# When background norm steps, stores and chained reads are put into the queues of a fused attention and gated feed-forward kernel

## The chip, the cores and the metric

The kernel runs on all 8 cores of one Trainium2 chip, each core with its own share of the batch and no exchange between cores. The metric is device microseconds of the slowest core, as the median of several executions. One further execution was taken by the hardware profiler; all rows below are of its slowest core, core 4.

## What is computed

The input x is 32 sequences of 2048 rows of 1024 float32; a core has 4 sequences, that is 64 row tiles of 128 rows. Norm means a layer norm without scale and shift.

```
y   = x + norm(attention(norm(x)))        # 16 heads of 64, q, k, v and output projections with biases
out = y + norm(ffn(norm(y)))              # silu(gate) * up, hidden 3072, int weights times 1/127
```

Weights and activations that go into TensorE are bf16, sums are f32. The three norms used below are LN1 (of x, ahead of q, k, v), the norm of the attention output with the first sum, followed by LN3 (of y, ahead of gate and up), and the final norm with the second sum.

## The kernel before, in words

The program is written as five instruction lists, one per engine, each worked through strictly in the order in which Python put the instructions (`Queues`, lines 38 to 90). An instruction waits for the semaphores it names, and everything behind it in the same list waits too. All loads and stores of the steady state are issued by SyncE (SP), also in that order; weight casts go by GpSimd's queue.

**Blocks and phases.** A block is 512 rows; there are 16. The schedule has a prologue (k, v, q projections of blocks 0 to 3), then 16 phases, then a tail. Phase b computes the attention of block b in 64 steps: each step has 4 score matmuls (`qk_step`, line 801), two exponentials of 128x1024 on ScalarE (line 806), and the products with v and with ones (`pv_step`, lines 827 and 837). A step is split into two gaps, so a phase has 128 gaps, and each gap may take a chunk of other work from `place`. A chunk is 8 matmuls into one PSUM bank and its evacuation, or 8 transposes. In phases 0 to 15 the chunks share two banks (6 and 7) in turn, so a chunk can start only when the chunk two before it has been evacuated.

**What lies in a phase.** From phase 2 on: gaps 0 to 19 hold output projections (o) of block b-1 and down projections (d) of block b-2; gaps 20 to 79 ("rest") hold 12 more pieces of d, then for b below 12 the 8 k, 8 v and 8 q chunks of block b+4, with four LN3 transposes (t3) of block b-1 spread among them, the last one at the end; gaps 80 to 127 hold the 48 gate and up chunks (gu) of block b-1, one a gap, and up to phase 10 four LN1 transposes (t1) of block b+5 at gaps 94, 95, 111 and 126. Phases 0 and 1 have no or fewer d, o and gu chunks. In phases 12 to 15 there are no projections, and rest and gu together are spread over gaps 20 to 127.

**Evacuations.** k and q go from PSUM to a staging tile kst (3 slots) on ScalarE (line 471) and from there to DRAM; v goes on VectorE to vst (2 slots, line 501). Gate: tanh on ScalarE (line 669), then a multiply on VectorE (line 671) which frees the bank; up: a multiply on VectorE (line 677). o goes on VectorE (line 630), d on ScalarE (line 755), t3 on VectorE (line 420), t1 on ScalarE (line 418).

**Background tasks.** The norms are Python generators in a list `bg`: `ln1_task` (line 378: statistics, then apply), `lno_task` (line 566: statistics, sum with x and a store of y, statistics, apply, reload), `fin_task` (line 704) and `norm` of one head pair (line 862: a first yield that does nothing, four reciprocals of 0.92 us, one multiply). `pump(n)` (line 287) takes n steps: it pops the first task, does one step and puts the task back in second place. A step that finds its task blocked (`yield 0`) uses up its turn, so with two blocked tasks in front the third is never reached. `ensure` runs a task to its end at once. In the main loop pump comes after the chunk of the gap, two steps a gap with a few exceptions.

**Reads that are chained.** LN1 has two xin slots: when tile t is applied, the load of tile t+2 is put into SP's list at once (`xin_load`, line 369). The third and fourth tile of a block (t4 of 2 and 3) call `ensure` on the task two before. LN1 of block b+5 starts at gap 76 and from phase 0 on has one slot of normalised rows (lnb), which the transposes of a t1 chunk release. `xr_load` (line 556) is the same for x and y in the second norm. `kv_load` (line 780) loads k, q, v of a head pair every 16 gaps (at gap 16k+14) and waits for the latest stores of all kst and vst slots.

Of the kernel before, what the change touches and what calls it, by code (L numbers as in the profile page):

```python
# [98 lines left out]
def build_program(nseq=NSEQ):  # L99
# [38 lines left out]
    kst = sb("kst", [128, 3 * 512], BF16)  # L138
    vst = sb("vst", [128, 2 * 512], BF16)
# [238 lines left out]
    def ln1_task(blk, t4):  # L378
        n = 4 * blk + t4
        if t4 >= 2:  # L380
            ensure(ln1_tasks[blk][t4 - 2])
        sl, xs = xin_place(n)
        k, t = stats(xs, [xin_tok[n]])
# [64 lines left out]
    def kq_chunk(kind, blk, oc):  # L448
        key = (kind, blk, oc // 2)

        def go():
# [15 lines left out]
            sl = kst_n["n"] % 3  # L467
# [3 lines left out]
            te = q.act(lambda e: e.activation(dst, bank(b), AF.Identity, bias=bias),  # L471
                       [tp, kst_tok[sl], t_bk, t_bq])
# [6 lines left out]
            kst_tok[sl] = q.dma(lambda e: e.dma_start(out=d, in_=dst), s_kst[sl], [te])  # L479
        return Chunk(go, [key])  # L480

    def v_chunk(blk, n, t4):
        keys = [("v", blk, 2 * n), ("v", blk, 2 * n + 1)]

        def go():
            b = next_bank()
            fm = ln1_fm[blk]
            for di in range(8):
# [9 lines left out]
            sl = vst_n["n"] % 2  # L498
# [9 lines left out]
            vst_tok[sl] = q.dma(lambda e: e.dma_start(  # L508
                out=d, in_=dst.rearrange("p (j c) -> p j c", c=128)), s_vst[sl], [te])
# [56 lines left out]
    def lno_task(blk, t4):  # L566
        n = 4 * blk + t4
        sl = n % 2
        if t4 >= 2:
            ensure(lno_tasks[(blk, t4 - 2)])  # L570
# [4 lines left out]
        mr = mrk[:, n % 16:n % 16 + 1]  # L575
        tl = xr_tok[n]
# [10 lines left out]
        ts = q.dma(lambda e: e.dma_start(out=X1D[row:row + 128, :], in_=xs), s_x1s[sl], [t])  # L587
        x1_stored[(blk, t4)] = ts
# [311 lines left out]
    for b in range(nblk):  # L900
# [24 lines left out]
        else:  # L925
# [197 lines left out]
```

How the kernel before makes its waits and increments, by code:

```python
            def body(eng):  # L73
                held = {}
                for fn, toks, sem, amt in steps:
                    for s, v in toks:
                        if held.get(s.name, 0) < v:
                            eng.wait_ge(s.handle, v)
                            held[s.name] = v
                    inst = fn(eng)
                    if sem is not None:
                        inst.then_inc(sem.handle, amt)
```

## Time and profile before

| | us |
|---|---|
| median of 3 executions | 4844.42 (4842.41 to 5197.78) |
| profiled execution, its own time | 4844.52 |
| its span, slowest core (core 4) | 4843.0 |
| spans of the eight cores | 4808.3 to 4843.0 |
| mean granted TensorE clock, core 4 | 0.977 |

The span runs from the first to the last instruction of a core. Engines are PE (TensorE matmuls), PEld (its weight loads), DVE (VectorE), ACT (ScalarE), POOL (GpSimd) and SPq (SyncE, which only issues). L806 is line 806 of the kernel before. A wait is written with what ended it, as "DVE bst <- DMA xin<-x". The granted clock is 1.00 at 2.4 GHz and 0.50 at 1.2 GHz; a value between is a mean over the stretch. A row of a stretch gives its start and end, its length, then for PE, PEld, DVE, ACT and POOL the busy us and the number of instructions, then the granted clock, the busy share of the DMA engines and GB/s; a row that begins with sum adds up several such stretches. A row of a timeline gives start, duration, engine, line, operation and, in brackets, how long the engine sat idle before it and what ended that.

### The profile page before, as it was taken

Reading aid. Unit: us, or ns where it says so; the run is one execution under the profiler, and the core shown is the slowest. Engines: PE = TensorE matmul, PEld = TensorE weight load, DVE = VectorE, ACT = ScalarE, POOL = GpSimd, SP = SyncE. Lnnn points to the kernel's source line nnn. Section 1 sums busy time; section 2 is a strip of 40 time slices with the busy share of each in tenths; the row PEclk is TensorE's granted clock in tenths of the full one; section 3 lists DMA queues with packets and bytes.
Section 4 is the critical chain, followed back from the end, with each engine's and each line's share of the span. In section 5 each row is a group of like instructions: output and inputs, shape, how many; then the busy total and the mean of one; then the engine's idle time right before and its main releaser. Section 6 shows DMA issues by size and latency. Waiting matters only on the chain.

```text
span 4843.0 us, 83348 instructions; the slowest of 8 cores (4808.3 to 4843.0 us)
## 1 busy us (share of the span) xinstructions
PE 4419.5 (91%) x30193; PEld 1665.9 (34%) x30720; DVE 2084.2 (43%) x3075; ACT 2637.8 (54%) x3137; POOL 332.0 (7%) x828
## 2 busy tenths in 40 slices
PE   6887799899999999999899898998999999999999
PEld 3322233333333333333333333333333333333334
DVE  3223244353443434534444444434435454545453
ACT  2465655556555555555556555564555656565621
POOL 1001001000010000100000010000100000000010
PEclk9999999999999999999999999999999999999999
DMA  7477744444444443543535435443444443434333
GB/s 169 130 154 192 196 151 142 148 148 156 140 152 148 151 152 134 171 146 130 170 129 172 143 137 167 136 162 129 144 157 147 136 144 127 153 123 148 127 122 105
DMA packets 296398, 712.75 MB, mean 147 GB/s; under 512 B 93568, under 2 KB 142720, under 8 KB 295552
## 3 DMA queue, kind: packets, MB, share of 16 engines
q1 hardware_dynamic: 291360, 679.59, 42.3%
q0 software_dynamic: 4640, 27.79, 3.8%
q8 instruction: 257, 4.21, 0.4%
q14 instruction: 141, 1.16, 0.1%
HBM read 611.33 MB, written 138.41 MB: 155 GB/s over the span
## 4 chain that ended last, share of the span: by engine, by line
PE 73%; DMA 8%; DVE 7%; issue 5%; ACT 4%; POOL 1%; SPq 1%; DVEq 0%; POOLq 0%; ACTq 0%
PE ps L660 26%; PE ps L744 12%; PE ps L801 9%; PE ps L827 9%; PE ps L457 7%; PE ps L837 4%; PE ps L491 3%; ACT e_t L806 2%; DMA k_d<-kst 2%; DMA v_d<-vst 2%; PE ps L616 2%; DMA xin<-x 2%; DVE bst L326 1%; DMA q_d<-kst 1%; DVE bst L327 1%
## 5 line engine op out<-in xcount | busy, mean ns | idle before, releaser
L806 ACT ACTIVATE e_t<-ps 128x1024 bf16<-128x1024 f32 x2048 | 1976.8, 1022 | 1037.6 <-PE ps L801 1037.5
L660 PE MATMUL ps<-ln_t,ring 128*128 128x512 bf16 x5909 | 1408.1, 388 | 152.9 <-DVE th_t L671 83.2
L660 PEld LDWEIGHTS ps<-ln_t,ring 128*128 128x128 bf16 x6144 | 574.2, 99 | 953.8 <-issue 356.1
L744 PE MATMUL ps<-wd_t,h_t 128*128 128x512 bf16 x2972 | 686.9, 379 | 47.1 <-ACT e_t L806 17.2
L801 PE MATMUL ps<-kv_t 64*128 64x512 bf16 x4096 | 640.8, 386 | 87.6 <-ACT e_t L806 82.7
L827 PE MATMUL ps<-e_t,kv_t 128*32 128x512 bf16 x8192 | 637.4, 388 | 0.0
L671 DVE SCALAR_TENSOR_TENSOR th_t<-th_t,ps 128x512 f32<-128x512 f32 x384 | 263.3, 686 | 810.5 <-ACT th_t L669 810.4
L669 ACT ACTIVATE th_t<-ps 128x512 f32<-128x512 f32 x384 | 229.3, 597 | 443.3 <-PE ps L660 433.9
L866 DVE RECIPROCAL dn_t<-dn_t 128x128 f32<-128x128 f32 x512 | 455.8, 922 | 0.7
L744 PEld LDWEIGHTS ps<-wd_t,h_t 128*128 128x128 bf16 x3072 | 281.7, 98 | 439.8 <-issue 133.1
L837 PE MATMUL ps<-e_t,ones 128*32 128x512 bf16 x4096 | 403.5, 383 | 3.4 <-DVE dn_t L858 3.4
L677 DVE SCALAR_TENSOR_TENSOR h_t<-th_t,ps 128x512 bf16<-128x512 f32 x384 | 260.7, 679 | 222.6 <-PE ps L660 217.1
L457 PE MATMUL ps<-ln_t,ring 128*128 128x512 bf16 x1330 | 320.8, 385 | 28.0 <-DVE vst L501 18.9
L335 POOL TENSOR_SCALAR rs<-mv 128x1 f32<-128x1 f32 x256 | 56.9, 222 | 4141.0 <-DVE mv L328 4140.7
L801 PEld LDWEIGHTS ps<-kv_t 64*128 64x128 bf16 x4096 | 126.3, 94 | 522.9 <-issue 516.4
L857 DVE COPY on_t<-ps 128x512 f32<-128x512 f32 x128 | 88.2, 689 | 476.2 <-PE ps L837 475.2
L827 PEld LDWEIGHTS ps<-e_t,kv_t 128*32 128x32 bf16 x8192 | 124.2, 94 | 426.6 <-issue 426.6
L616 PE MATMUL ps<-ring,attn_t 128*128 128x512 bf16 x979 | 227.5, 383 | 19.1 <-DVE attn_t L870 8.9
L755 ACT ACTIVATE of_t<-ps 128x512 f32<-128x512 f32 x128 | 76.5, 597 | 243.7 <-PE ps L744 234.9
L501 DVE TENSOR_TENSOR vst<-ps,bvb 128x512 bf16<-128x512 f32 x128 | 87.6, 684 | 277.2 <-PE ps L491 196.7
L457 PEld LDWEIGHTS ps<-ln_t,ring 128*128 128x128 bf16 x1408 | 127.2, 99 | 215.0 <-issue 85.6
L471 ACT ACTIVATE kst<-ps,bkt_s 128x512 bf16<-128x512 f32 x128 | 88.0, 687 | 197.0 <-PE ps L457 145.6
(61 smaller groups left out, 2514.7 us busy)
## 6 DMA issues: line engine op xcount, KB each, us to landing
ring<-wgu_bf SPq DMA_DIRECT2D x384, 512.0 KB, 3.7
kv_t<-k_d SPq DMA_DIRECT2D x128, 512.0 KB, 3.9
kv_t<-v_d SPq DMA_DIRECT2D x128, 512.0 KB, 6.0
xr<-x SPq DMA_DIRECT2D x70, 512.0 KB, 4.6
ring<-wo_bf SPq DMA_DIRECT2D x64, 512.0 KB, 3.3
x_d<-xr SPq DMA_DIRECT2D x64, 512.0 KB, 2.7
xf<-x_d SPq DMA_DIRECT2D x64, 512.0 KB, 5.9
out<-xf SPq DMA_DIRECT2D x64, 512.0 KB, 3.3
```

The lines of the kernel that those rows point to most:

```text
L457: tp = q.pe(lambda e, o0=o0, di=di: e.matmul(bank(b), w[:, o0:o0 + 128], fm[:, di * 512:(di + 1) * 512], start=(di == 0), stop=(di == 7)), ...
L616: tp = q.pe(lambda e, w=w, d0=d0, di=di: e.matmul(bank(b), attn_t[:, di * 512 + t4 * 128:di * 512 + (t4 + 1) * 128], w[:, d0:d0 + 512], st ...
L660: tp = q.pe(lambda e, o0=o0, di=di: e.matmul(bank(b), w[:, o0:o0 + 128], ln3_t[:, di * 512:(di + 1) * 512], start=(di == 0), stop=(di == 7 ...
L669: tt = q.act(lambda e: e.activation(th, bank(b), AF.Tanh, scale=0.5 * QSC), [tp, th_free[sl]])
L671: t1 = q.dve(lambda e: e.scalar_tensor_tensor(th, th, 1.0, bank(b), ALU.add, ALU.mult), [tt])
L677: te = q.dve(lambda e: e.scalar_tensor_tensor(dst, th, 0.5 * QSC * QSC, bank(b), ALU.mult, ALU.mult), [tp, gate["t1"]] + h_gate + h_free)
L744: tp = q.pe(lambda e, hc=hc: e.matmul(bank(b), h_t[:, hc * 512 + t4 * 128:hc * 512 + (t4 + 1) * 128], wd_t[:, hc * D + n * 512:hc * D + (n ...
L801: tp = q.pe(lambda e, lo=lo, hi=hi, kt=kt, j=j, hd=hd: e.matmul(bank(2 * j + hd), kv_t[lo:hi, base + kt * 128:base + (kt + 1) * 128], kv_t ...
L806: te = q.act(lambda e, j=j, sl=sl: e.activation(e_t[:, sl * 1024:(sl + 1) * 1024], ps[:, 1024 * j:1024 * (j + 1)], AF.Exp, scale=0.125), [ ...
L827: q.pe(lambda e, hd=hd, sl=sl, kt=kt, va=va, p0=p0: e.matmul(ps[p0:p0 + 32, 2048:2560], kv_t[:, va:va + 32], e_t[:, sl * 1024 + hd * 512:s ...
L837: tp = q.pe(lambda e, hd=hd, sl=sl, p0=p0: e.matmul(ps[p0:p0 + 32, 2560:3072], ones, e_t[:, sl * 1024 + hd * 512:sl * 1024 + (hd + 1) * 51 ...
L866: t = q.dve(lambda e, d=d: e.reciprocal(d, d), [to, tb])
```

## The change

Six things change, all in the order in which work is put into the lists; nothing that is computed changes.

1. `pump` tries the first four tasks and takes the first that can make a step, so blocked tasks are passed over. Of the first two it changes the order after each step.
2. In the main loop pump comes ahead of the gap's chunk: one step if the gap has a chunk, two if not, and one more between tanh and the multiply of each gate chunk. In the tail it is one step ahead of each chunk.
3. `defer(k, fn)` keeps a DMA back until the clock, which `tick` advances once per chunk or gap, has gone k on: k, q and v stores 1, stores of y and of the output 2, LN1 loads 1 or 2, reloads of xr 6. A task whose load has not been put in yet calls `flush`, which puts in all that is held back. The third and fourth LN1 and second-norm tiles yield until the task two before is done, where they ran it to its end.
4. kst has 4 slots, vst 3. For blocks 0 to 4 every second k or q chunk is evacuated on VectorE.
5. t3 transposes move: after 2, 7, 12 and 17 of the 24 k, v, q chunks; in phases 12 to 15 after 3, 6, 9 and 12 of the 12 pieces of d.
6. In the prologue block 0 does its 8 k chunks first and then its 8 v chunks, where they took turns.

```diff
     def pump(n):
+
         for _ in range(n):
-            if not bg:
-                return
-            task = bg.pop(0)
-            if next(task["gen"], None) is None:
-                task["done"] = True
-            else:
-                bg.insert(min(1, len(bg)), task)
+            for task in list(bg[:4]):
+                if advance(task):
+                    if not task["done"] and task is bg[0] and len(bg) > 1:
+                        bg[0], bg[1] = bg[1], bg[0]
+                    break
+    held_back = []
+    clock = {"t": 0}
+    def defer(k, fn):
+        held_back.append((clock["t"] + k, fn))
+    def tick():
+        clock["t"] += 1
+        for item in list(held_back):
+            if item[0] <= clock["t"]:
+                held_back.remove(item)
+                item[1]()
+    def flush():
+        while held_back:
+            held_back.pop(0)[1]()
...
     def ln1_task(blk, t4):
-        if t4 >= 2:
-            ensure(ln1_tasks[blk][t4 - 2])
+        while t4 >= 2 and not ln1_tasks[blk][t4 - 2]["done"]:
+            yield 0
         sl, xs = xin_place(n)
+        if n not in xin_tok:
+            flush()
...
         elif n >= 16:
-            xin_load(n + 2)
+            defer(2, lambda: xin_load(n + 2))
...
-            te = q.act(lambda e: e.activation(dst, bank(b), AF.Identity, bias=bias),
-                       [tp, kst_tok[sl], t_bk, t_bq])
+            need = [tp, kst_tok[sl], t_bk, t_bq]
+            if blk <= 4 and oc % 2:
+                te = q.dve(lambda e: e.tensor_scalar(dst, bank(b), bias, None, ALU.add), need)
+            else:
+                te = q.act(lambda e: e.activation(dst, bank(b), AF.Identity, bias=bias), need)
...
-            kst_tok[sl] = q.dma(lambda e: e.dma_start(out=d, in_=dst), s_kst[sl], [te])
+            def store():
+                kst_tok[sl] = q.dma(lambda e: e.dma_start(out=d, in_=dst), s_kst[sl], [te])
+            defer(1, store)
...
     def lno_task(blk, t4):
-        if t4 >= 2:
-            ensure(lno_tasks[(blk, t4 - 2)])
+        while t4 >= 2 and not lno_tasks[(blk, t4 - 2)]["done"]:
+            yield 0
+        if n not in xr_tok:
+            flush()
...
+        defer(2, store)
         yield 1
...
-        xr_free[sl] = [ts, t]
         lno_res[(blk, t4)] = (lsl, t)
-        yield 1
-        xr_load(n + 2)
+        def reload():
+            xr_free[sl] = [x1_stored[(blk, t4)], t]
+            xr_load(n + 2)
+        defer(6, reload)
...
                            [tp, th_free[sl]])
+                pump(1)
                 t1 = q.dve(lambda e: e.scalar_tensor_tensor(
...
-    pro = t1_list(0) + kv_chunks(0)
+    pro = t1_list(0) + k_chunks(0) + v_chunks(0)
...
-                rest = spread(rest, t3, 4, len(rest))
+            nd = len(rest) - (24 if b + 4 < nblk else 0)
+            at = [nd + 2 + 5 * t for t in range(4)] if len(rest) > nd else [
+                nd * (t + 1) // 12 * 3 for t in range(4)]
+            for t in reversed(range(4)):
+                rest.insert(at[t], t3[t])
...
-                for c in place.get(gap, []):
+                here = place.get(gap, [])
+                tick()
+                pump(1 if here else 2)
+                for k, c in enumerate(here):
+                    if k:
+                        tick()
                     c.go()
-                pump(2 if gap % 16 < 12 or gap % 16 > 13 else (1, 0)[gap % 16 - 12])
```

The v store and the output store are put off in the same way by 1 and 2, and the first LN1 loads by 1 or 2.

## Rows read from the trace of the kernel before

**Rows 1.** Stretches, busy us per engine, clock, DMA: prologue, phases 0, 1, 4, 11, 13.
```profile
0.00:200.60 200.60, 152.19 (x757) 71.80 (x772) 61.97 (x109) 50.92 (x67) 25.87 (x58) 0.99 0.60 148
200.60:430.20 229.60, 176.53 (x1389) 60.61 (x1409) 56.12 (x80) 155.91 (x182) 15.17 (x31) 0.92 0.72 168
430.20:722.10 291.90, 242.90 (x1701) 88.92 (x1728) 117.49 (x174) 161.80 (x192) 20.58 (x47) 0.95 0.65 174
...
1319.70:1616.40 296.70, 275.83 (x1889) 103.84 (x1920) 130.38 (x192) 165.17 (x196) 18.89 (x48) 0.98 0.45 149
...
3401.90:3683.50 281.60, 268.88 (x1860) 100.65 (x1892) 120.82 (x175) 161.51 (x192) 15.21 (x40) 0.99 0.44 148
...
3922.00:4160.40 238.40, 228.84 (x1665) 81.58 (x1696) 115.11 (x169) 149.81 (x176) 14.72 (x40) 0.99 0.40 138
```
**Rows 2.** Waits of PE in phase 4: us, times, longest.
```profile
PE ps L660 <- DVE th_t L671: 7.5, 3, 4.2
PE ps L660 <- DVE ln_t L420: 2.5, 1, 2.5
```
**Rows 3.** Sums over phases 2 to 10: gaps 44 to 68, 80 to 88, 94 to 100.
```profile
sum 430.40, PE 385.68 PEld 140.32 DVE 213.94 ACT 262.02 POOL 19.21; mean PE 42.85 PEld 15.59 DVE 23.77 ACT 29.11 POOL 2.13
sum 238.70, PE 192.49 PEld 70.70 DVE 86.46 ACT 100.11 POOL 16.99; mean PE 21.39 PEld 7.86 DVE 9.61 ACT 11.12 POOL 1.89
sum 195.60, PE 155.58 PEld 63.44 DVE 120.00 ACT 95.59 POOL 6.67; mean PE 17.29 PEld 7.05 DVE 13.33 ACT 10.62 POOL 0.74
```
**Rows 4.** Single stretches: phase 11 gaps 94 to 100 and 88 to 94; phase 8 gaps 44 to 68; phase 0 gaps 32 to 44.
```profile
3600.80:3615.40 14.60, 14.28 (x95) 5.48 (x96) 9.30 (x13) 8.79 (x11) 0.00 (x0) 1.00 0.54 190
3586.30:3600.80 14.50, 14.34 (x96) 5.44 (x96) 4.12 (x6) 7.61 (x9) 0.00 (x0) 1.00 0.30 110
...
2601.50:2647.10 45.60, 41.33 (x315) 15.31 (x320) 23.46 (x33) 29.09 (x34) 2.20 (x5) 1.00 0.71 220
...
259.70:275.50 15.80, 13.72 (x120) 4.46 (x121) 5.35 (x8) 11.22 (x13) 0.49 (x1) 1.00 0.92 158
```
**Rows 5.** Timeline of phase 3 around gap 80: start, us, engine, line, what [idle before].
```profile
1190.70 0.33 SPq L375 DMA_DIRECT2D xin<-x  x1
...
1196.53 0.69 DVE L326 BATCH_NORM_STATS2 bst<-xin 128x6 f32<-128x512 f32 x1 [5.30 <-DMA xin<-x]
...
1198.05 0.67 DVE L671 SCALAR_TENSOR_TENSOR th_t<-th_t,ps 128x512 f32<-128x512 f32 x1
```
**Rows 6.** Timeline of phase 3 around gaps 94 to 96.
```profile
1227.95 3.38 DVE L866 RECIPROCAL dn_t<-dn_t 128x128 f32<-128x128 f32 x4
...
1234.98 3.54 PE L660 MATMUL ps<-ln_t,ring 128*128 128x512 bf16 x8 [4.24 <-DVE th_t L671]
...
1235.63 0.33 SPq L375 DMA_DIRECT2D xin<-x  x1
...
1240.03 0.69 DVE L326 BATCH_NORM_STATS2 bst<-xin 128x6 f32<-128x512 f32 x1
```
**Rows 7.** Timeline of phase 4 gaps 46 to 51, k chunks.
```profile
1424.72 0.37 SPq L479 DMA_DIRECT2D k_d<-kst  x1
...
1431.29 0.69 ACT L471 ACTIVATE kst<-ps,bkt_s 128x512 bf16<-128x512 f32 x1 [2.90 <-DMA k_d<-kst]
...
1433.03 0.61 PE L801 MATMUL ps<-kv_t 64*128 64x512 bf16 x2 [2.33 <-ACT e_t L806]
```
**Rows 8.** Timelines of the prologue, phase 0 (gaps 100 to 112), phase 1 (gaps 14 to 20).
```profile
46.97 3.57 PE L491 MATMUL ps<-wd_t,ln_t 128*128 128x512 bf16 x8 [14.38 <-DMA wd_t<-wv]
...
401.49 1.26 ACT L471 ACTIVATE kst<-ps,bqt_s 128x512 bf16<-128x512 f32 x2 [10.92 <-DMA q_d<-kst]
...
480.70 0.61 PE L801 MATMUL ps<-kv_t 64*128 64x512 bf16 x2 [5.30 <-ACT e_t L806]
```
**Rows 9.** DMA issues of the page: count, KB each, median us to landing.
```profile
xr<-x SPq DMA_DIRECT2D x70, 512.0 KB, 4.6
...
x_d<-xr SPq DMA_DIRECT2D x64, 512.0 KB, 2.7
```

More of the change, by code:

```diff
@@ L137, in build_program @@
     of_t = sb("of_t", [128, 3 * D], F32)
-    kst = sb("kst", [128, 3 * 512], BF16)
-    vst = sb("vst", [128, 2 * 512], BF16)
+    kst = sb("kst", [128, 4 * 512], BF16)
+    vst = sb("vst", [128, 3 * 512], BF16)
     on_t = sb("on_t", [128, 512], F32)
@@ L393, in ln1_task @@
         if n + NX0 < 16:
-            xin_load(n + NX0)
+            defer(1, lambda: xin_load(n + NX0))
         elif n >= 16:
-            xin_load(n + 2)
+            defer(2, lambda: xin_load(n + 2))
         elif n >= 14:
-            xin_load(16 + n % 2)
+            defer(2, lambda: xin_load(16 + n % 2))
     fm_free = {}
@@ L423, in transpose_chunk @@
         return Chunk(go)
-    s_kst = [q.sem("s_kst%d" % i) for i in range(3)]
+    s_kst = [q.sem("s_kst%d" % i) for i in range(4)]
     kst_n = {"n": 0}
-    kst_tok = [None] * 3
-    s_vst = [q.sem("s_vst%d" % i) for i in range(2)]
+    kst_tok = [None] * 4
+    s_vst = [q.sem("s_vst%d" % i) for i in range(3)]
     vst_n = {"n": 0}
-    vst_tok = [None] * 2
+    vst_tok = [None] * 3
     ln1_fm = {}
@@ L466, in go @@
                     h_gate.append(tp)
-            sl = kst_n["n"] % 3
+            sl = kst_n["n"] % 4
             kst_n["n"] += 1
@@ L497, in go @@
             unit_done(keys[1], tp)
-            sl = vst_n["n"] % 2
+            sl = vst_n["n"] % 3
             vst_n["n"] += 1
@@ L507, in go, with store @@
             d = VD[p0:p0 + 4, :, kt * 128:(kt + 1) * 128].rearrange("j p c -> p j c")
-            vst_tok[sl] = q.dma(lambda e: e.dma_start(
-                out=d, in_=dst.rearrange("p (j c) -> p j c", c=128)), s_vst[sl], [te])
+            def store():
+                vst_tok[sl] = q.dma(lambda e: e.dma_start(
+                    out=d, in_=dst.rearrange("p (j c) -> p j c", c=128)), s_vst[sl], [te])
+            defer(1, store)
         return Chunk(go, keys)
@@ L586, in lno_task, with store @@
         st_free[k] = mrk_tok[(blk, t4)]
-        ts = q.dma(lambda e: e.dma_start(out=X1D[row:row + 128, :], in_=xs), s_x1s[sl], [t])
-        x1_stored[(blk, t4)] = ts
+        def store():
+            x1_stored[(blk, t4)] = q.dma(
+                lambda e: e.dma_start(out=X1D[row:row + 128, :], in_=xs), s_x1s[sl], [tx])
+        tx = t
+        defer(2, store)
         yield 1
@@ L721, in fin_task, with store @@
         st_free[k] = t
-        xf_free[sl] = q.dma(lambda e: e.dma_start(out=OUT[row:row + 128, :], in_=xs),
-                            s_out[sl], [t])
+        def store():
+            xf_free[sl] = q.dma(lambda e: e.dma_start(out=OUT[row:row + 128, :], in_=xs),
+                                s_out[sl], [t])
+        defer(2, store)
     def d_chunks(blk, t4):
@@ L1008, in build_program @@
             ln1_start(1 + (2, 30, 50).index(n))
+        tick()
         c.go()
         pump(1)
+    flush()
     kv_load(0)
@@ L1053, in build_program @@
                     f(*args)
-                for c in place.get(gap, []):
+                here = place.get(gap, [])
+                tick()
+                pump(1 if here else 2)
+                for k, c in enumerate(here):
+                    if k:
+                        tick()
                     c.go()
-                pump(2 if gap % 16 < 12 or gap % 16 > 13 else (1, 0)[gap % 16 - 12])
     fill["banks"] = [6, 7, 0, 1, 2, 3]
@@ L1063, in build_program @@
     for c in post:
+        tick()
+        pump(1)
         c.go()
-        pump(2)
     while bg:
         pump(1)
+    flush()
     q.put("sync", lambda e: e.nop(), [xf_free[0], xf_free[1]])
```

3 lines of the change are left out of this document (removed).

## The prediction

> **What bounds the kernel now.** I first cut the span into the prologue, the 16 phases and the tail with the view of stretches [rows 1]. Phase 4 stands for phases 2 to 10 (296.3 to 301.1 us each): TensorE is busy 275.8 of 296.7 us, so TensorE bounds the kernel, and the losses are its idle time (20.9 us here) and its lower clock (0.98 in the mean). Phase 11 is the same phase without LN1 and its four transposes, and takes 281.6 us at 0.99: some 15 us of a steady phase hang on a small part of its work. Phases 0 and 1 are far worse: 53 and 49 us idle, clock 0.92 and 0.95. Phases 12 to 15 (phase 13 is shown) have 9.6 us idle.
>
> The view of TensorE's waits in phase 4 [rows 2] names the largest: 7.5 us for VectorE's multiply of the gate (L671), which frees a bank, and 2.5 us for the LN3 copy (L420). Then I summed the same gaps of phases 2 to 10 [rows 3] and set them beside undisturbed stretches [rows 4]. Gaps 80 to 88 take 238.7 / 9 = 26.5 us; at the undisturbed rate of gate and up chunks (14.5 us for six gaps, 2.42 a gap) they would take 19.3, an excess of 7.2. Gaps 94 to 100 take 21.7, in phase 11 14.6; 2 to 3 us of the difference is the work of two transposes (busy 17.3 against 14.3, part of it at low clock), so 4 to 5 are lost. Gaps 44 to 68, with the k and v chunks, take 47.8, at best 45.6 (phase 8), with 41.3 busy.
>
> The timelines show the causes. At gap 80 [rows 5] LN1's load of its third tile is issued at 1190.70, its statistics stand in VectorE's list ahead of the first gate multiply and wait 5.30 us for it, and the multiply comes at 1198.05. At gap 94 [rows 6] four reciprocals run in a burst of 3.4 us: two blocked LN1 tasks have held the first two places of the list since gap 79, so the norm of the head pair got no turn and the epilogue had to force it; TensorE waits 4.24 us. At gaps 46 to 51 [rows 7] a k store issued at 1424.72 is landed only at 1431.29, ScalarE waits 2.90 us for its slot, and the exponentials behind it hold TensorE 2.33 us.
>
> **Part 1 and 2, pump.** With four tasks looked at, LN1's three blocked tasks and the pair's norm all fit, so the norm gets through between gaps 79 and 83 and the burst at gap 94 goes: 4.24 us of wait and the low clock behind it. What is late next is the fourth LN1 tile: its load is put in at gap 96, two ticks after the second tile's apply, behind a weight load that waits for the chunk of gap 95; its statistics are taken by the new step between tanh and multiply of gap 96. Before, the same load took at most 4.4 us (1235.63 to 1240.03) [rows 6]. Issued about 1 us before gap 96 and landing 4.4 to 5.8 us later, with 1.6 us of statistics and 0.7 us of multiply, it frees the bank 0 to 1.6 us after TensorE wants it. I take 1 us of new stall: gain 3.3 a phase (between 0 and 5). The step counts suffice: a phase needs 84 steps, and 108 chunk gaps, 20 empty ones and 24 gate chunks give 172.
>
> **Part 3, the LN1 load at gap 78.** I followed the list by hand. Gap 76 has no chunk: two statistics; gap 77: first apply, its load put off by two ticks; gap 78: the second tile is blocked, the third is not, its load is missing, so flush puts it in at once, one gap before it was due, and its statistics go in right behind. So the wait does not vanish; it starts about two gaps earlier. SyncE reaches the load only after the three loads of gap 78 (some 3 us into that gap), it lands 5.8 us on (1190.70 to 1196.53) [rows 5], and with 1.6 us of statistics, two reciprocals of 0.9 and the multiply of 0.7 the bank comes free about 13.1 us after gap 78 begins. TensorE wants it at gap 82: four gaps of 2.42 and 1.1 us of attention, 10.8. A stall of 2.4 us is left, and about 1.3 us of low clock. Part 5 takes the last LN3 transposes from gap 79 to some 12 gaps earlier, so the 2.5 us for L420 [rows 2] go too. Of the excess of 7.2 I leave 3.7: gain 3.5 a phase, between 0 (the wait only moves) and 7.2.
>
> **Part 4 and the put-off stores.** The k chunks come 2.4 to 3.1 us apart. A fourth slot gives one chunk more, the later issue takes up to one gap away, so at worst it is even; but kv_load then no longer waits for the newest store, and the stores behind it leave sooner. The bounds are 0 and all idle time of gaps 44 to 68, 47.8 - 41.3 = 6.5; phase 8 is 2.2 below the mean as it is [rows 4]. I take 3 a phase. The evacuation of k and q on VectorE is in no row; the nearest is the multiply from PSUM of 0.67 us [rows 5], against the same on ScalarE, so it costs nothing while VectorE has room (56 of 230 us busy in phase 0) [rows 1]; without that cover it is 0.7 us for each of some 20 chunks.
>
> Against the put-off stores speaks a rule: the Trainium skill (DMA: Bandwidth & Descriptors, section Queues, rings and completion order) says that a queue's descriptors are consumed in ring order on each DMA engine, so a store put behind the 1.1 MB of a kv load waits for it. The trace agrees: the store of rows 7, issued right behind such a load, took 6.6 us. If every put-off store lost 2 us by that, the 3 us a phase would shrink to about 1 and the sum would be 4715.
>
> **The sum.** Steady phases 2 to 10: 9 x (3.5 + 3.3 + 3.0) = 88. Phase 11 has the store waits, no LN1: 4. Phase 0: at its undisturbed rate (15.8 us for 12 gaps [rows 4]) 128 gaps take 169, so at most 61 can go. Its worst wait, 10.9 us for a q store [rows 8], is one that a fourth slot and evacuation on two engines shorten; but the DMA engines are busy 72% with casts, which the change leaves. I take 24, bounds 0 and 61. Phase 1: below phase 11 by 24 d chunks of at most 2.42 it would be 224, so at most 68; it has the same three waits (5.30 us for an exponential behind a k store [rows 8], the LN1 load, the burst) and one step instead of two a gap among the o evacuations. I take 25, bounds 0 and 68. Prologue: TensorE stands 14.4 us for the v weights [rows 8] with seven k chunks ready to run; after, they run there. Of that I take 6, as the DMA engines are full of weight loads and stores of eight v chunks in a row then wait for slots; bounds 0 and 14.4. Phases 12 to 15: the last t3 stays at the end of the pieces of d, so nothing, within 2 us each. Tail: nothing, one step a chunk is enough for 28 steps. Together 6 + 24 + 25 + 88 + 4 = 147. The profiled execution took 4844.5 us (span 4843.0), the median is 4844.4, so no correction: 4844.5 - 147 = 4697, rounded 4695.
>
> **Rivals.** (A) The waits go altogether: 14 + 45 + 45 + 9 x (6.5 + 7.2 + 4.5) + 7 = 275, 4570 us. For it: phase 11 shows 281.6 with little of them. Against: flush, as followed above.
>
> (B) The waits move and stay, nearly no change: gaps 80 to 88 gain nothing, gaps 94 to 100 only 1, phases 0 and 1 half, the prologue and phase 11 3 each: 9 x 4 + 24 + 6 = 66, 4778 us. For it: a load that flush pulls forward has its reader right behind it in VectorE's list; and the DMA engines, not the slots, may set phase 0 (0.72 busy). Against: the starved norm is a matter of the list alone.
>
> (C) Slower: every chained read becomes a wait at the head of VectorE's list. A reload of xr now comes after the store of y (2.7 us) and takes 4.6 [rows 9]; if flush puts both in and the sum follows within a gap, VectorE stands 7.3 us, twice a phase, and twice 5.8 us for LN1. That is 26.2 against the 12.2 of excess now, + 14 in phases 1 to 10, and 14.6 in phases 11 to 15: 140 + 73, less 60 of the other gains: 4997 us. It decides at the distance from flush to the step that reads: below about two gaps (4.84 us) it bites. Against: by my count the second norm's third tile is flushed at gap 19 and read at gap 21, with the store long landed.
>
> **How the numbers follow.** The forecast has 0.63 (by itself 4640 to 4745), A 0.08, B 0.22, C 0.07. The range leaves out most of A and C: 4620 to 4785. A measurement of this kernel can tell about 2% from no change, 97 us, so faster is below 4748: 0.73 (the forecast, A and a little of B); within 2% 0.20 (B); slower 0.07 (C).
>
> **What would show it.** Right: phases 2 to 10 at 285 to 289 us with a clock of 0.98 to 0.99; no fourfold reciprocal burst and under 2 us of wait for L671 at gaps 94 to 100; one wait for xin of 3 to 8 us a phase still in VectorE's list, but TensorE's wait for L671 at gap 82 down to 2 to 3 us; no wait for L420 in phases 2 to 10; ScalarE's waits for k and q stores down by more than half; phase 0 near 205, phase 1 near 267. Wrong: phases 2 to 10 above 293, or waits of VectorE for xr in every phase.

## The result, and the profile after

The changed kernel takes 0.988 of the time before, with a 95% interval of 0.985 to 0.991: about 60 us less, at 4782 to 4784 us. Executions in which the cores of one die ran at a lower clock than those of the other are left out of the times and ratios here. The profiled execution took 4784.3 us with a span of 4782.7 on core 6, against 4844.5 and 4843.0 before. The forecast was 4695 us, with a range up to 4785; rival B, where the waits move and stay, had 4778.

The lines of the code have moved: the gate and up matmuls are now L696, the gate multiply L708, the LN3 copy L439, LN1's statistics L343, its load L392, the q and k copies L492 (VectorE) and L494 (ScalarE); where an experiment takes a line out, the gate multiply is L707. First the stretches of the profile after, in the columns of [rows 1] and in the same order: prologue, phases 0, 1, 4, 11 and 13.

```profile
0.00:202.00 202.00, 153.80 (x774) 72.17 (x774) 78.94 (x133) 35.33 (x43) 25.95 (x58) 0.97 0.62 147
202.00:421.50 219.50, 175.61 (x1410) 59.74 (x1410) 67.39 (x96) 146.28 (x166) 15.13 (x31) 0.94 0.77 175
421.50:707.00 285.50, 242.15 (x1729) 87.44 (x1728) 117.62 (x175) 161.71 (x192) 20.82 (x47) 0.95 0.66 178
1290.10:1582.40 292.30, 277.99 (x1921) 103.26 (x1921) 129.94 (x192) 165.03 (x196) 19.83 (x48) 0.99 0.47 152
3338.70:3613.20 274.50, 272.40 (x1891) 100.66 (x1891) 119.30 (x174) 161.37 (x192) 16.14 (x40) 1.00 0.45 152
3854.20:4094.20 240.00, 232.07 (x1697) 82.01 (x1696) 114.51 (x169) 149.56 (x176) 16.74 (x40) 0.99 0.40 137
```

Phases 2 to 10 run from 707.0 to 3338.7 us, 292.4 each, where they took 297.8 (722.1 to 3401.9): 5.4 us gained of the 9.8 foreseen. Phase 0 gained 10.1 of 24, phase 1 6.4 of 25, phase 11 7.1 where 4 was foreseen. The prologue and phases 12 to 14 are longer, by 1.4 and some 2 us each. The forecast had 147 us; of the 87 that are missing, 40 lie in phases 2 to 10, 33 in phases 0 and 1, 7 in the prologue and 10 in phases 12 to 15 and the tail, while phase 11 gave 3 more than foreseen.

The sums over phases 2 to 10 answer to [rows 3]: gaps 44 to 68, 80 to 88, 94 to 100. The last line is the sum of gaps 8 to 20.

```profile
sum 389.30, PE 381.22 PEld 138.56 DVE 160.33 ACT 261.18 POOL 0.00; mean PE 42.36 PEld 15.40 DVE 17.81 ACT 29.02 POOL 0.00
...
sum 232.40, PE 194.21 PEld 70.46 DVE 90.53 ACT 96.49 POOL 6.67; mean PE 21.58 PEld 7.83 DVE 10.06 ACT 10.72 POOL 0.74
...
sum 174.20, PE 141.18 PEld 58.26 DVE 103.23 ACT 95.59 POOL 6.68; mean PE 15.69 PEld 6.47 DVE 11.47 ACT 10.62 POOL 0.74
...
sum 262.70, PE 262.70 PEld 98.76 DVE 160.20 ACT 125.13 POOL 45.78; mean PE 29.19 PEld 10.97 DVE 17.80 ACT 13.90 POOL 5.09
```

And the same gaps 8 to 20 of the kernel before:

```profile
sum 283.90, PE 259.70 PEld 98.06 DVE 218.01 ACT 125.21 POOL 52.39; mean PE 28.86 PEld 10.90 DVE 24.22 ACT 13.91 POOL 5.82
```

Divided by nine: gaps 44 to 68 fell by 4.6 us (430.4 - 389.3), gaps 94 to 100 by 2.4, gaps 8 to 20 by 2.4, which the prediction didn't foresee; but gaps 80 to 88 only by 0.7 (238.7 to 232.4). These add up to 10.0 a phase; 4.6 of it was given back in the other gaps: 1.3 at gaps 76 to 80, where a chunk of matmuls now stands in place of eight transposes, 1.0 at 100 to 112, 2.0 at 126 and 127, 0.4 elsewhere.

TensorE's waits of the whole stretch of phases 2 to 10 (us in total, times, longest) show where. Before:

```profile
PE ps L660 <- DVE th_t L671: 72.6, 26, 4.8
...
PE ps L660 <- DVE ln_t L420: 22.7, 9, 2.5
```

After:

```profile
PE ps L696 <- DVE th_t L708: 94.5, 36, 5.1
...
PE ps L429 <- DVE th_t L708: 11.5, 9, 1.3
```

The LN3 copy is gone from the list, but the wait for the gate multiply, the one that the change was to take away, has grown: four times a phase in place of three. The second line had 2.6 us in all before: at gap 111 the LN1 transposes now wait 1.3 us a phase for the bank of a gate chunk. The timeline after of phase 4 around gap 80 (to be set beside [rows 5]) shows the longest of the four.

```profile
1446.26 0.32 SPq L831 DMA_DIRECT2D kv_t<-v_d  x1
...
1447.16 1.80 SPq L392 DMA_DIRECT2D xin<-x  x1
...
1455.58 0.69 DVE L343 BATCH_NORM_STATS2 bst<-xin 128x6 f32<-128x512 f32 x1 [7.53 <-DMA xin<-x]
...
1457.10 1.71 DVE L906 RECIPROCAL dn_t<-dn_t 128x128 f32<-128x128 f32 x2
...
1458.72 0.63 DVE L708 SCALAR_TENSOR_TENSOR th_t<-th_t,ps 128x512 f32<-128x512 f32 x1
...
1459.50 2.72 PE L696 MATMUL ps<-ln_t,ring 128*128 128x512 bf16 x6 [5.12 <-DVE th_t L708]
```

LN1's third load is issued behind the loads of the next head pair. Its statistics stand at VectorE's head for 7.53 us, two reciprocals and the gate multiply come behind them, and TensorE stands 5.12 us and goes on at the low clock (0.87 in the mean of this stretch, 1448.1 to 1475.3). At gap 94 the burst of four reciprocals [rows 6] is gone, but one reciprocal now lies between the tanh and the multiply:

```profile
1493.56 0.60 ACT L705 ACTIVATE th_t<-ps 128x512 f32<-128x512 f32 x1
...
1494.43 0.95 DVE L906 RECIPROCAL dn_t<-dn_t 128x128 f32<-128x128 f32 x1
1495.30 0.63 DVE L708 SCALAR_TENSOR_TENSOR th_t<-th_t,ps 128x512 f32<-128x512 f32 x1
...
1496.07 1.89 PE L696 MATMUL ps<-ln_t,ring 128*128 128x512 bf16 x8 [2.56 <-DVE th_t L708]
...
1502.64 0.69 DVE L343 BATCH_NORM_STATS2 bst<-xin 128x6 f32<-128x512 f32 x1 [3.09 <-DMA xin<-x]
...
1504.96 3.61 PE L696 MATMUL ps<-ln_t,ring 128*128 128x512 bf16 x16 [0.40 <-DVE th_t L708]
```

TensorE waits 2.56 us there instead of 4.24, and 0.40 us for the multiply behind the statistics of the fourth LN1 tile. The same pattern, tanh at 1577.25, reciprocal at 1578.13, multiply at 1579.00, wait of 2.56, stands at gap 126, where before the first reciprocal came behind the multiply and the wait was 1.57 us.

### The profile page after: what moved, and what is told of

The parts are those of the page before. It is cut to its first block, busy times and chain, and to the rows that moved or that the text cites. A ratio compares the mean times of both kernels' runs of the same rounds, so it can differ in the third digit from the quotient of the medians.

```text
span 4782.7 us, 83991 instructions; the slowest of 8 cores (4759.9 to 4782.7 us)
## 1 busy us (share of the span) xinstructions
PE 4462.7 (93%) x30720; PEld 1661.7 (35%) x30720; DVE 2104.5 (44%) x3115; ACT 2610.5 (55%) x3097; POOL 349.6 (7%) x828
## 4 chain that ended last, share of the span: by engine, by line
PE 82%; DMA 6%; DVE 5%; ACT 4%; issue 3%; SPq 1%; POOL 0%; DVEq 0%; ACTq 0%; POOLq 0%
PE ps L696 27%; PE ps L784 13%; PE ps L841 10%; PE ps L867 10%; PE ps L476 8%; PE ps L652 5%; PE ps L516 4%; PE ps L877 4%; DMA xin<-x 3%; ACT e_t L846 3%; DMA xr<-x 1%; DVE bst L343 1%; DVE bst L344 1%; DVE th_t L708 1%; DMA v_d<-vst 1%
## 5 line engine op out<-in xcount | busy, mean ns | idle before, releaser
L696 PE MATMUL ps<-ln_t,ring 128*128 128x512 bf16 x6144 | 1442.7, 387 | 129.3 <-DVE th_t L708 107.6
L696 PEld LDWEIGHTS ps<-ln_t,ring 128*128 128x128 bf16 x6144 | 573.7, 99 | 960.4 <-issue 361.3
L784 PE MATMUL ps<-wd_t,h_t 128*128 128x512 bf16 x3072 | 703.3, 380 | 7.8 <-DVE h_t L714 6.5
L708 DVE SCALAR_TENSOR_TENSOR th_t<-th_t,ps 128x512 f32<-128x512 f32 x384 | 259.2, 675 | 797.4 <-ACT th_t L705 797.2
L352 POOL TENSOR_SCALAR rs<-mv 128x1 f32<-128x1 f32 x256 | 68.1, 266 | 4072.2 <-DVE mv L345 4071.9
L476 PE MATMUL ps<-ln_t,ring 128*128 128x512 bf16 x1408 | 329.0, 380 | 0.2 <-DVE ln_t L439 0.2
L652 PE MATMUL ps<-ring,attn_t 128*128 128x512 bf16 x1024 | 239.8, 386 | 8.1 <-DVE attn_t L910 8.1
L343 DVE BATCH_NORM_STATS2 bst<-of_t 128x6 f32<-128x512 f32 x128 | 87.2, 681 | 269.7 <-ACT of_t L795 269.4
```

What stands on the lines that cost most here:

```text
L476: tp = q.pe(lambda e, o0=o0, di=di: e.matmul(bank(b), w[:, o0:o0 + 128], fm[:, di * 512:(di + 1) * 512], start=(di == 0), stop=(di == 7)), ...
L652: tp = q.pe(lambda e, w=w, d0=d0, di=di: e.matmul(bank(b), attn_t[:, di * 512 + t4 * 128:di * 512 + (t4 + 1) * 128], w[:, d0:d0 + 512], st ...
L696: tp = q.pe(lambda e, o0=o0, di=di: e.matmul(bank(b), w[:, o0:o0 + 128], ln3_t[:, di * 512:(di + 1) * 512], start=(di == 0), stop=(di == 7 ...
L708: t1 = q.dve(lambda e: e.scalar_tensor_tensor(th, th, 1.0, bank(b), ALU.add, ALU.mult), [tt])
L784: tp = q.pe(lambda e, hc=hc: e.matmul(bank(b), h_t[:, hc * 512 + t4 * 128:hc * 512 + (t4 + 1) * 128], wd_t[:, hc * D + n * 512:hc * D + (n ...
```

## The experiments

Each is compared with the kernel before on the same chip. Where a sum of gaps is given, it is worked out as above from the starts of the steps in the two traces.

**LN1 started at gap 68 instead of 76.**

```diff
-                if gap == 76 and 5 <= b + 5 < nblk:
+                if gap == 68 and 5 <= b + 5 < nblk:
```

> The changed kernel (4784 us) with LN1 of block b+5 started at gap 68 in place of 76, nothing else. Theory: what is left at gaps 80 to 88 (25.8 us a phase in phases 2 to 10, against 19.4 in phase 11) is the LN1 load that is issued right behind the k, q, v loads of gap 78 and takes 8.4 us to land, with its statistics ahead of the first gate multiply. Started 8 gaps earlier the load has landed before gap 78: gaps 80 to 88 go to about 20 us in phases 2 to 10 and by 6 in phase 1, so 9 x 5.8 + 6 = 58 us less, near 4726; gaps 94 to 100 and 126 to 128 stay. Rival: the first gate multiply is late in any case, for the reciprocals and steps put in front of it, or the wait only moves among the q chunks: gaps 80 to 88 within 1 us of 25.8, or gaps 68 to 80 longer by as much; 4775 to 4795.

4732 us, ratio 0.977 (0.975 to 0.978), 51 us below the change. Gaps 80 to 88 fell by 6.4 us a phase in phases 2 to 10 and by 9.1 in phase 1. As expected, so the wait of gap 80 is the load's, and it can be moved to where it hurts less: a phase fell by 5.3 us, as 0.6 came back at gaps 32 to 44 and as much at gaps 94 to 100.

**No step between tanh and multiply.**

```diff
                 tt = q.act(lambda e: e.activation(th, bank(b), AF.Tanh, scale=0.5 * QSC),
                            [tp, th_free[sl]])
-                pump(1)
```

> The changed kernel without the one step between tanh and the multiply of each gate chunk. Theory: at gaps 94, 110 and 126 the transposes of LN1 or the epilogue of a head pair leave the gate chunk's own multiply exposed, and the reciprocal of 0.95 us put in front of it is paid in full, at gap 126 with low clock behind it. Without it gaps 94 to 100 lose 1 us, 100 to 112 1 us, 126 to 128 2 us, and gaps 80 to 88 1 us (two reciprocals fewer ahead of the multiply): 9 x 4 to 5 = 36 to 45 us less, near 4744. Rival: the step fills idle time of VectorE and keeps the norms going; without it the norms fall back, the epilogue forces reciprocals again at gap 94, and the time is 4784 or more.

4712 us at best, ratio 0.973 (0.971 to 0.975): more than expected. Phases 2 to 10 fell by 7.8 us each (7.2 on core 1 of the same execution): 2.2 at gaps 80 to 88, 2.0 at 94 to 100, 1.0 at 100 to 112, 2.0 at 126.

**Steps behind the chunk again.**

```diff
-                pump(1 if here else 2)
                 for k, c in enumerate(here):
                     if k:
                         tick()
                     c.go()
+                pump(1 if here else 2)
```

> The changed kernel with the steps of a gap put behind its chunk again in the 16 phases (count of steps, task choice and put-off DMAs as changed). Theory: the place of the steps matters only where a waiting or long step lies ahead of an evacuation that is exposed: gaps 44 to 56 of phases 12 to 15 go back from 26.2 to 24.5 us (1.57 us of statistics ahead of the last LN3 copy), 4 x 1.7 = 7 us, and phases 2 to 11 change by under 1 us each: 4770 to 4782. Rival: the place is what brought the gain in phases 2 to 11 (gaps 8 to 20 and 44 to 68): without it they lose 3 us or more each, 4810 or more.

4736 to 4746 us, ratio 0.978 (0.976 to 0.980). The order of step and chunk counts for more than I had thought, and against the change: gaps 80 to 88 fell by 2.2 us, 100 to 112 by 1.0, 126 by 2.0. Phases 12 to 14 fell by 1.8 each. This kernel still has the step between tanh and multiply, and yet the costs at gaps 100 to 112 and 126 are gone. Its timeline in phase 4, gap 126, shows why:

```profile
1284.71 0.69 DVE L708 SCALAR_TENSOR_TENSOR th_t<-th_t,ps 128x512 f32<-128x512 f32 x1
1285.31 0.94 DVE L906 RECIPROCAL dn_t<-dn_t 128x128 f32<-128x128 f32 x1
...
1285.54 1.89 PE L696 MATMUL ps<-ln_t,ring 128*128 128x512 bf16 x8 [1.85 <-DVE th_t L708]
```

The reciprocal comes behind the multiply again. A pair's norm begins in this gap with a yield that does nothing: with steps behind the chunk the step after tanh takes that one, with steps ahead the empty yield is used up before the chunk, and the step after tanh takes a reciprocal.

**Nothing put off.**

```diff
     def defer(k, fn):
-        held_back.append((clock["t"] + k, fn))
+        fn()
```

> The changed kernel with every put-off DMA issued at once, as before the change. Theory: of the 4.6 us that gaps 44 to 68 gained a phase, half is the free SyncE list (stores not in front of the k, q, v loads) and comes back, 10 x 2.3 = 23 us more; phase 1 gains 5 where its second norm's reload was put off and then waited for (7 and 3 us on VectorE at gaps 8 to 20): about 4800. Rival: the slots did it all and the putting off is worth nothing: gaps 44 to 68 within 0.5 us, 4775 to 4788; if the chained reads lose by being late, under 4770.

4727 us, ratio 0.975 (0.973 to 0.977). My theory, that late stores are part of the gain, fell: gaps 44 to 68 did not move (0.0 us), so putting the stores off is worth nothing there. The rival held: gaps 80 to 88 fell by 6.4 us a phase, because LN1's load is now ahead of the next pair's loads. The timeline of another kernel with nothing put off (three parts undone, below) in phase 4 shows it:

```profile
1420.79 0.37 SPq L392 DMA_DIRECT2D xin<-x  x1
...
1423.81 0.32 SPq L827 DMA_DIRECT2D kv_t<-k_d  x1
...
1425.96 0.69 DVE L343 BATCH_NORM_STATS2 bst<-xin 128x6 f32<-128x512 f32 x1 [2.12 <-DMA xin<-x]
...
1427.95 0.69 DVE L707 SCALAR_TENSOR_TENSOR th_t<-th_t,ps 128x512 f32<-128x512 f32 x1 [0.38 <-ACT th_t L705]
```

The load is issued 3.0 us ahead of the pair's first, at 1420.79, and its reader starts 5.2 us later, where it was 8.4 us (1447.16 to 1455.58); the multiply then waits for its tanh, as it should.

**Slots alone.** The kernel before, with this and nothing else:

```diff
-    kst = sb("kst", [128, 3 * 512], BF16)
-    vst = sb("vst", [128, 2 * 512], BF16)
+    kst = sb("kst", [128, 4 * 512], BF16)
+    vst = sb("vst", [128, 3 * 512], BF16)
...
```

> The kernel before with 4 slots of kst and 3 of vst, and nothing else. Theory: in the change the gain of gaps 44 to 68 (3.0 + 1.6 us a phase in phases 2 to 10) comes from the slots alone, since putting the stores off was worth 0.0 there. Then gaps 44 to 68 fall by about 4.6 us a phase here too, 10 x 4.6 = 46, and phase 0 by about 5: 4844 - 51 = 4793 us. Rival: more slots only help together with the step ahead of the chunk; then gaps 44 to 68 stay within 1 us of before and the time is 4835 to 4845.

4781 us, ratio 0.987 (0.985 to 0.990): by itself as much as the whole change. The sum of gaps 44 to 68:

```profile
sum 385.00, PE 379.89 PEld 137.69 DVE 217.54 ACT 261.81 POOL 19.16; mean PE 42.21 PEld 15.30 DVE 24.17 ACT 29.09 POOL 2.13
```

385.0 against 430.4 before and 389.3 in the change: 5.0 us a phase, 4.4 of them idle time of TensorE and 0.6 of its busy time. Phase 0 fell by 15.2 us, more than in the change. The rest of the change, taken together, adds nothing.

**Three parts undone**: nothing put off, no step between tanh and multiply, steps behind the chunk (the three edits above together).

> The changed kernel with three parts undone at once: no step between tanh and the gate multiply, steps behind the chunk again, nothing put off. Theory: the three losses lie in different places (LN1's third load at gaps 80 to 88: 6.4 us a phase; steps ahead of the multiplies and copies at gaps 100 to 112 and 126: 3 us) and add up: 9 x 9.4 = 85 in phases 2 to 10, and about 2 in each of phases 12 to 14, against the changed kernel's 4783: 4692 us. Rival: they are one loss (the step in front of a wait is harmful only because the load is late), so that little is added to what each alone gave: 4725 us.

4669 us, ratio 0.964 (0.962 to 0.965): 113 us below the change, more than the sum that I expected from the places, which left out the 2.1 us at gaps 94 to 100. Gaps 80 to 88 and 94 to 100 of phases 2 to 10:

```profile
sum 175.10, PE 175.10 PEld 65.84 DVE 89.78 ACT 96.49 POOL 6.65; mean PE 19.46 PEld 7.32 DVE 9.98 ACT 10.72 POOL 0.74
...
sum 154.90, PE 140.73 PEld 58.21 DVE 74.78 ACT 95.59 POOL 6.65; mean PE 15.64 PEld 6.47 DVE 8.31 ACT 10.62 POOL 0.74
```

Gaps 80 to 88 now take 19.5 us with TensorE busy throughout: the whole excess of 7.2 is gone. Gaps 94 to 100 take 17.2, 4.5 below before.

**Two parts undone**: nothing put off, no step between tanh and multiply; the steps stay ahead of the chunk.

> The changed kernel without the step between tanh and multiply and with nothing put off, but with the steps ahead of the chunk as the change has them. Theory: what cost at gaps 100 to 112 and 126 is a step that lies between a gate chunk's tanh and its multiply, which is gone here; steps ahead of the chunk alone cost only where a copy of the last LN3 rows follows them, in phases 12 to 15 (1.6 + 1.4 us). So 4668 + 4 x 3 = 4680 us. Rival: the place ahead of the chunk costs by itself in every phase (about 3 us at gaps 100 to 112 and 126): 4668 + 12 + 27 = 4707 us.

4667 us, ratio 0.963 (0.961 to 0.965), the same as with three. The theory's mechanism is right and its 12 us for phases 12 to 15 were 7 (1.8 each, 1.3 of them at gaps 44 to 56), which phases 2 to 10 made up (0.9 less each). So a step ahead of the chunk does no harm by itself; with it there, the step between tanh and multiply does. (With steps behind the chunk it was seen above to cost nothing at gaps 100 to 112 and 126, so there the cost is that of the two together.) Phase 4 around gap 94 with it (nothing put off):

```profile
1477.21 0.60 ACT L705 ACTIVATE th_t<-ps 128x512 f32<-128x512 f32 x1
1478.08 0.95 DVE L906 RECIPROCAL dn_t<-dn_t 128x128 f32<-128x128 f32 x1
1478.95 0.63 DVE L708 SCALAR_TENSOR_TENSOR th_t<-th_t,ps 128x512 f32<-128x512 f32 x1
1479.72 3.52 PE L696 MATMUL ps<-ln_t,ring 128*128 128x512 bf16 x8 [2.55 <-DVE th_t L708]
```

and without it (two parts undone):

```profile
1459.93 0.60 ACT L705 ACTIVATE th_t<-ps 128x512 f32<-128x512 f32 x1
1460.63 0.69 DVE L707 SCALAR_TENSOR_TENSOR th_t<-th_t,ps 128x512 f32<-128x512 f32 x1
1461.47 1.89 PE L696 MATMUL ps<-ln_t,ring 128*128 128x512 bf16 x8 [1.57 <-DVE th_t L707]
```

The reciprocal makes TensorE's wait 1.0 us longer, and the eight matmuls behind it then take 3.52 us instead of 1.89: the clock. The granted clock over those 3.6 us was 0.53. Together 2.6 us, which is what gaps 94 to 100 differ by; with the same pattern at gap 126 (1.8 in the mean) and 1.0 at gaps 100 to 112 this is 5.3 of the 5.6 us a phase. The granted clock of phases 2 to 10 is 0.99 with the step and 1.00 without.

**LN3 transposes spread as before**, on top of three parts undone:

```diff
-            nd = len(rest) - (24 if b + 4 < nblk else 0)
...
+            if rest:
+                rest = spread(rest, t3, 4, len(rest))
+            else:
+                rest = t3
```

> The kernel with three parts undone, and the LN3 transposes spread as before as well (the last at gap 79). What is left of the change is the choice of the task, the yields, the slots, the prologue's order and the copies on VectorE. Theory: the t3 move is worth what L420 cost (2.5 us a phase) less the 1.3 us that gaps 76 to 80 got longer: 4668 + 9 x 1.2 = 4679 us; gaps 94 to 100 stay 4.5 us below before and gaps 8 to 20 stay 2.4 below, as both come from the choice of the task. Rival: the move is what took the 2.4 us at gaps 8 to 20 or the gain at gap 94; then these go back and the time is 4690 to 4710.

4703 us at best, without an interval; span 4701.6. The number is in the rival's range, the place is the theory's: gaps 94 to 100 and 8 to 20 stay where they were within 0.1 us, so these two gains come from the choice of the task, the yields and the one step a gap. What grew is gaps 80 to 88, by 4.9 us a phase, with the old wait of gap 79 back:

```profile
PE ps L696 <- DVE ln_t L439: 25.5, 9, 3.6
```

The wait is 2.8 us in the mean and the stretch costs 4.9, since TensorE's clock is 0.87 or 0.93 there in seven of the nine phases, where it is 1.00 without the wait. These are figures of the slowest core: on the other seven the wait is 2.4 to 2.6 us, the low clock comes in two to five of the nine phases, and the stretch costs 3.2 to 4.0.

**Copies of k and q on ScalarE alone** (the condition for VectorE made false), in the changed kernel.

> The changed kernel with every k and q chunk evacuated on ScalarE (no chunk on VectorE in the prologue and phase 0). Theory: in phase 0 it is the landing of the q stores among the weight loads that sets the pace, not the engine that waits for the slot; phase 0 stays within 3 us of 219.5, and the prologue, where VectorE's list also holds the v evacuations, falls by 1 to 4: 4779 us. Rival: the second engine is what gained phase 0 its 10 us; then phase 0 goes back to about 230 and the time is 4793.

4780 to 4787 us, ratio 0.987 (0.985 to 0.989); phase 0 +0.3, prologue -0.8. The engine doesn't matter there.

**Turns of k and v in the prologue as before**, in the changed kernel.

> The changed kernel with k and v chunks of block 0 taking turns in the prologue again. Theory: the new order only swapped the wait for the v weights (14.4 to 3.1 us) for waits on k slots; the prologue is then 199 to 203 us here too, 4781 to 4784 in all. Rival: the order did save some 6 us and another part of the change spent them; then the prologue is some 208 us and the time 4789.

4786 us at best, ratio 0.988 (0.987 to 0.990); the prologue takes 202.8 us, against 202.0. TensorE waits in it for the v weights:

```profile
PE ps L516 <- DMA wd_t<-wv: 15.2, 1, 15.2
```

In the changed kernel it has these instead:

```profile
PE ps L476 <- DVE vst L526: 8.2, 1, 8.2
...
PE ps L516 <- DMA wd_t<-wv: 3.1, 2, 2.7
```

12 us of wait for v weights went, and 8.2 for a v slot came; the 4 us left did not show in the time. The order is worth nothing that these runs can tell.

**The kernel before with LN1 at gap 68** (the first edit, made in the kernel before).

> The kernel before with LN1's tasks started at gap 68 instead of 76, and nothing else. Theory: of the excess of 7.2 us in gaps 80 to 88 the wait for LN1's third load holds about 4.7 and the LN3 copy of gap 79 the other 2.5; the load now comes before the first gate multiply, so gaps 80 to 88 fall by about 4.7 us in phases 0 to 10, 11 x 4.7 = 52: 4844 - 52 = 4792 us. Rival: the early steps only move the wait in front of the v and q copies of gaps 70 to 79, and the time stays at 4835 to 4850.

4794 us, ratio 0.989 (0.986 to 0.991), where theory had 4792, but with other terms: gaps 80 to 88 fell by 6.3 us a phase in phases 2 to 10 and not by 4.7 (phase 1 by 10.4), phase 0 by nothing, and gaps 44 to 56 gave back 0.7.

**The best of both**: the changed kernel with LN1 at gap 68, no step between tanh and multiply, steps behind the chunk; stores and reads still put off.

> The changed kernel with LN1 started at gap 68, no step between tanh and multiply, steps behind the chunk, and the stores and reads put off as the change has them. Theory: an early start takes the LN1 load out of the way as well as putting nothing off does, and the reload of xr, put off, is not read at the head of VectorE's list in phase 1; so phases 2 to 10 as with three parts undone (281 us) and phase 1 some 10 us less: 4658 us. Rival: reads put off lose again elsewhere (gaps 94 to 100, the second norm at gaps 8 to 32), and the time is 4680 or more.

4669 us, ratio 0.965 (0.959 to 0.970; three executions at 4667 to 4669, one at 4704), the same as with nothing put off. Phase 1 is only 1.4 us better than there, not 10: VectorE still waits 13.0 us once for xr, 13.9 there. With the LN1 load out of the way, putting off costs nothing and gains nothing.

**Put together**, spans of the slowest core, each line one part further on; "phase" is the mean of phases 2 to 10:

| kernel | span | step | phase |
|---|---|---|---|
| before | 4843.0 | | 297.8 |
| + slots | 4782.5 | -60.5 | 292.4 |
| + choice of the task, yields, one step a gap (with prologue order, copies on VectorE) | 4701.6 | -80.9 | 285.5 |
| + LN3 transposes moved | 4664.1 | -37.5 | 281.2 |
| + steps ahead of the chunk | 4664.5 | +0.4 | 280.3 |
| + step between tanh and multiply | 4726.6 | +62.1 | 285.9 |
| + DMAs put off = the change | 4782.7 | +56.1 | 292.4 |

The change holds 179 us of gain and gives 118 back in two parts, each of which one edit of a line undoes. In another order the two losses share differently (70 for the inner step where DMAs are put off, 48 for putting off where there is no inner step), so each is a range, not one number. The +62.1 stands there with the steps ahead of the chunk: putting those behind again, with the step after tanh left in, took some 40 us off the change. And the -37.5 is that of one core: the other cores of the run without the LN3 move have spans of 4677.4 to 4689.1, against 4653.5 to 4661.9 with it, some 26 us apart.

## Why the prediction was wrong

The step that failed is the count of steps in Part 1 and 2. It asked whether the steps that pump takes suffice (172 for 84) and priced the added one only as the carrier of the fourth LN1 tile's statistics, at 1 us of new stall, of which 0.40 came. What it left at nothing is what the added step puts at gaps 94, 110 and 126 between a tanh and the multiply that frees the bank, once another step ahead of the chunk has used up the norm's empty yield: a reciprocal of 0.95 us. It delays the bank by as much where TensorE waits for it anyway, beside an LN1 transposition, and the longer wait can cost the clock as well: 2.6 us for 1.0. That is 62 us which the sum doesn't hold. Part 3 counts two such reciprocals, but at gap 80 alone.

**Part 3** had the mechanism right: the put-off load is flushed at gap 78 behind the pair's three loads, and its reader follows at once. Its size was off. It took the landing of 5.8 us from a load [rows 5] that was issued 2.9 us after the last of the pair's loads, which in that timeline before is

```profile
1187.76 0.43 SPq L791 DMA_DIRECT2D kv_t<-v_d  x1
```

After the change the load is issued 0.9 us behind it, and the reader came 8.4 us after the issue, and the issue some 4 us into gap 78 instead of 3. (The terms as given add up to 12.9 us and not 13.1, which makes the forecast stall 2.1.) With the multiply 3 us later than worked out, TensorE's stall was 5.1 instead of 2.4 us and the gain 0.7 instead of 3.5 a phase. The rule of the Trainium skill (DMA: Bandwidth & Descriptors, section Queues, rings and completion order), that a queue's descriptors are consumed in ring order on each DMA engine, was set against the put-off stores; the runs show 0.0 us there. It bore on the put-off load, and the traces are in keeping with it: 5.2 us when issued ahead of the pair's loads, 8.4 right behind them.

**Gaps 94 to 100** were forecast at 3.3 and gave 2.4, with 4.5 to be had without the inner step. The burst went as said; the starved norm was a matter of the list alone. **Gaps 8 to 20** were missed: they come with the same part, 2.4 us a phase from phase 2 on. VectorE's waits for GpSimd's short sums (rs) over phases 2 to 10 went from 115 to 71 us, so `ensure`, which ran a task's steps in one go, may have made them; this is not shown, as the yields and the one step a gap were not tried by themselves. **Gaps 44 to 68** were taken at 3.0 out of bounds of 0 to 6.5; 4.6 came, and 5.0 with the slots alone. (The 6.5 sets the mean length of nine phases against the busy time of phase 8; the mean idle time by [rows 3] is 5.0.) ScalarE's waits for k stores in phases 2 to 10, 16.8 us before, are gone. **The t3 move** was priced at its wait of 2.5; with the low clock that follows in some phases, gaps 80 to 88 gain 4.9 by it on the slowest core and 3.2 to 4.0 on the others, where nothing else is late. **Phases 12 to 15** were set at nothing; phases 12 to 14 lost some 2 us each. Two parts cost there: the LN3 move 2.0 us each (235.6 us without it, 237.6 with it, both with three parts undone), and the steps ahead of the chunk 1.8, as the last LN3 copy now finds a step ahead of it in VectorE's list. In phase 13 after:

```profile
3951.14 0.68 DVE L343 BATCH_NORM_STATS2 bst<-of_t 128x6 f32<-128x512 f32 x1
...
3952.64 0.67 DVE L439 COPY ln_t<-ps 128x1024 bf16<-128x1024 bf16 x1
...
3953.55 2.72 PE L696 MATMUL ps<-ln_t,ring 128*128 128x512 bf16 x6 [5.04 <-DVE ln_t L439]
```

**Phases 0 and 1 and the prologue** were estimates between wide ends (24 of 61, 25 of 68, 6 of 14.4), and all three were too high. No version gained more than some 15 us in phase 0 or 14 in phase 1, and none gained over 1 in the prologue. In phase 0 a q store's landing holds TensorE about as long whichever engine waits for it. Before, behind ScalarE's wait of 10.9 us [rows 8], and after, behind one of VectorE of 11.5 us:

```profile
PE ps L410 <- ACT kst L471: 10.0, 1, 10.0
...
PE ps L476 <- DVE kst L492: 10.7, 1, 10.7
```

In phase 1 a wait like that of rival C appears, there alone. VectorE's waits for the reload of xr in phase 1, 2.6 us before, after and in the changed kernel with nothing put off:

```profile
DVE xr L612 <- DMA xr<-x: 10.2, 2, 6.9
...
DVE xr L612 <- DMA xr<-x: 9.8, 1, 9.8
```

So it doesn't come from putting the reload off, as C had it: with nothing put off it is as long, and 13.9 us with three parts undone. Slots alone have 2.7; what brings it is the choice of the task, the yields or the one step a gap, and which of them was not tried. In phases 2 to 10 VectorE waits 5.4 us for xr in all, as the forecast said against C. What else holds phase 1 was not settled: the longest single stall of TensorE there is 9.6 us in the change (for the copy on_t, which stands behind these reads in VectorE's list), 10.6 with slots alone (an exponential) and 13.9 in the best of both (on_t).

Rival B was nearest in its time and in its place (gaps 80 to 88 gain nothing), not in its sum: it had gaps 94 to 100 at 1 and phases 0 and 1 at half. Of the signs that the prediction named, the wait for the LN3 copy and the fourfold burst went as said; phases 2 to 10 came to 292.4 us and not 285 to 289, and the wait at gap 94 to 2.56 and not under 2.

## What to carry to other kernels

Price an added step by what stands right behind it in its engine's list, not by whether the engine has room: 0.95 us of cheap work ahead of an instruction that frees a bank cost as much (62 us) as two more slots had gained (61). Which step falls there depends on every other place where steps are taken, so such places are to be tried together. Before putting a transfer off, look at what is issued in the time that it is put off; a read that slips behind others (here 512 KB behind 1.1 MB) has its reader wait for them too. And undo a change of many parts one by one even when it is faster: here two parts that one line each undoes hid 118 of 179 us.

## What was not expected of the hardware

Landing times of the same 512 KB shifted with the order of issue alone. The DMA issues of the page, after (count, KB each, median us to landing):

```profile
xr<-x SPq DMA_DIRECT2D x70, 512.0 KB, 6.5
...
x_d<-xr SPq DMA_DIRECT2D x64, 512.0 KB, 4.2
```

and in the changed kernel with nothing put off:

```profile
xr<-x SPq DMA_DIRECT2D x70, 512.0 KB, 4.8
...
x_d<-xr SPq DMA_DIRECT2D x64, 512.0 KB, 2.9
```

Before, they took 4.6 and 2.7 us [rows 9]. Put off, the reloads took 1.7 us longer and the stores 1.3, and almost nobody waited for them in phases 2 to 10; that xin, put off in the same way, cost 6.4 us a phase was a matter of its reader, which follows at once. And a short stall can cost more than itself: where TensorE stood 2.8 us at gap 80 (LN3 spread as before), the stretch grew by 4.9, with the granted clock at 0.87 to 0.93 of full speed in seven of nine phases, a mixture of its two levels of 1.2 and 2.4 GHz, where it was 1.00 without the stall. In the two phases in which it stayed at 1.00 the stall was 1.9 us and the stretch grew by 2.3. Not every stall did this: the one of 2.56 us at gap 94 in phase 4 of the change (1496.07 above) was followed by matmuls at full pace, 1.89 us for eight.
